# Layer 0 attention of a four-layer kernel: another order of the sequence tiles, a second place for turned tiles, and waits head by head

## The chip, the cores and the metric

The kernel is one program on one core of a Trainium2 chip. Its metric is the device time in microseconds (us) of that core. TensorE (PE) multiplies, VectorE (DVE), ScalarE (ACT) and GpSimd (POOL) do the rest, each from a queue of its own, in order, and the engines signal each other by semaphores.

## The reference

Four transformer layers run one after the other over x of shape (4, 1024, 128): B is 4 batches, T is 1024 positions, C is 128 channels. The change touches only the attention of layer 0, which has 16 heads in a latent space of 32:

```python
q_lat = q @ q2l_w.T + q2l_b; k_lat = k @ kv2l_w.T + kv2l_b; v_lat = v @ kv2l_w.T + kv2l_b
q_lat = q_lat * cos + _rotate_half(q_lat) * sin
k_lat = k_lat * cos + _rotate_half(k_lat) * sin
q_for_k = q_lat @ wqk_w.T + wqk_b
att = jnp.einsum('bhql,bhkl->bhqk', q_for_k, k_lat) * L ** (-0.5)
att = jnp.where(causal[None, None], att, -jnp.inf)
att = jax.nn.softmax(att, axis=-1)
y_lat = jnp.einsum('bhqk,bhkl->bhql', att, v_lat)
y = y_lat @ l2o_w.T + l2o_b
y = y.transpose(0, 2, 1, 3).reshape(B, T, C)
return y @ cproj_w.T + cproj_b
```

A query sees only the keys at or before it. Of 8 query tiles of 128 rows, tile r therefore works on r + 1 key tiles: tile 7 has eight times the work of tile 0.

## The kernel before

`latent_attention` goes through 4 batches of 4 groups, 16 groups in all, with 4 heads in a group. A group takes 8 steps, one for each query tile, in the order 0 to 7. All engines run one hand-written software pipeline over these steps, and run on from a group into the next one.

In step s, PE does this, in this order: `scores` of the tile two steps ahead (first chunk of up to 512 keys; four matmuls of 32 rows, one for each head, into four PSUM places `SCORES`); `values` of the tile of the step before (a product with the turned tiles `pT`, accumulated over the key tiles, and a small "spread" of the row scales); the first half of the `turn`s of this step's tile (a turn is four 128x128 transposes, one for each head, of the probabilities of one key tile); a `unit` of the next group's projections; the second chunk of scores, where the tile has more than 512 keys; the other turns; and a second unit. Twelve units make a group's q, k and v: `q`, `rq`, `k`, `rk`, `w` and `v` for each half of the sequence. They lie in steps 2 to 7, two in each.

DVE takes the row scales (`row_scale`, L956), moves the scores to SBUF with the mask and the running minimum (`evacuate`, L947 and L950), copies the output of `values` (`take_output`, L962) and reads the rotary units (L974). ACT takes the exponential (`exponential`, L1061) of the tile one step ahead, one instruction for each head over the whole row, and copies each turn to `pT` (`copy`, L1069), and reads the `w` and `v` units. Its order in a step is one head's exponential, the first half of the copies, two heads, a unit, the other copies, the fourth head, a unit. POOL adds the two parts of a rotation and multiplies the output by the row scales (`normalise`).

Turns and units share three PSUM banks in rotation (`RING`); a turn or unit waits until the entry three before it has been read. A turn of key tile 0 waits for the exponentials of all four heads of its tile. `scores` waits until DVE has evacuated all four heads of the chunk before, and DVE waits until all four heads' scores are there. At the start of the first group, two tiles of scores are made ahead. After the fourth group of a batch, `finish` makes the output projection and the residual. In the last group of a batch, `norm_ahead` turns the next batch's normalised input in steps 0 and 1, in the bank of `values`.

Of the kernel before, what the change touches and what calls it, by code (L numbers as in the profile page):

```python
# [19 lines left out]
P = 128  # L20
B, T, C = 4, 1024, 128
NT = T // P
# [685 lines left out]
def latent_attention(nc, t, norm, ahead):  # L708

    H, D, G = 4, LATENT_DIM, 4
    UNITS = [(kind, c) for c in range(NCH) for kind in ("q", "rq", "k", "rk", "w", "v")]
    NU = len(UNITS)
    UNITS_AT = {s: (2 * s - 4, 2 * s - 3) for s in range(2, NT)}
    SLOT_AT = [0, 5, 11, 18]
    ROOM = 26
    tag = "_L0"

    chunks = [(i, k, min((i + 1) * P, k + CHUNK)) for i in range(NT) for k in range(0, (i + 1) * P, CHUNK)]
    chunks_of = [[c for c, (j, _, _) in enumerate(chunks) if j == i] for i in range(NT)]
    NQ = len(chunks)
    turns = [(i, k) for i in range(NT) for k in range(i + 1)]
    turns_of = [[c for c, (j, _) in enumerate(turns) if j == i] for i in range(NT)]
    NTC = len(turns)

# [15 lines left out]
    with ExitStack() as ctx:  # L743
        adopt_norm(t, norm)
        open_sb(nc, ctx, t, **{
            "hT" + tag: ([P, T], F32), "qT" + tag: ([P, 2, T], F32), "kT" + tag: ([P, 2, T], F32),
            "vv" + tag: ([P, 2, NT, C], F32), "sc" + tag: ([P, H, ROOM * P], F32), "pT" + tag: ([P, NT * H, P], F32),
            "oT" + tag: ([P, G * T], F32), "mask" + tag: ([P, CHUNK], F32), "rope" + tag: ([P, 4, CHUNK], F32),
            "low" + tag: ([P, 4 * H], F32), "low0" + tag: ([P, 4 * H], F32),
            "rsum" + tag: ([P, 4 * H], F32), "rinv" + tag: ([P, 2 * H], F32), "oR" + tag: ([P, 2, 2 * P], F32), "att_out" + tag: ([P, C], F32),  # L750
# [18 lines left out]
        def await_unit_read(pe, n, u):  # L769
            kinds = ["wv".find(kind) >= 0 for kind, _ in UNITS[:u + 1]]  # L770
            if kinds[u]:
                pe.wait_ge(t.side_read, n * SIDE_UNITS + kinds.count(True))
            else:
                pe.wait_ge(t.rope_read, n * ROPE_UNITS + kinds.count(False))

        def bank_of(kind, c):
            return RING[place[kind, c] % 3]
# [22 lines left out]
        with nc.Block() as block:  # L800
            @block.tensor
            def _(pe):
# [13 lines left out]
                    mm.then_inc(t.unit_done, 1)  # L816

                def unit_ahead(n, g, u, next_b):
                    if u == 0 and next_b is not None:
                        pe.wait_ge(t.hT_ready, next_b * NCH + NCH)  # L820
                    await_bank(pe, n, "unit", u, True)
                    unit(n + 1, g, u, bank_of("unit", u))

                def scores(n, c, side):
                    i, k0, k1 = chunks[c]
                    if k0 == 0 and i in (0, 4):
                        await_unit_read(pe, n, UNITS.index(("w", i // 4)))
                        pe.wait_ge(t.rope_k, n * NCH + (i // 4 + 1))
                    pe.wait_ge(t.ev_done, n * (H * NQ) + (H * c + EV0))
                    for h in range(H):  # L830
                        mm = nc.tensor.matmul(SCORES[h][:, 0:k1 - k0], t.qT[quarter(h), side, i * P:(i + 1) * P],  # L831
                                              t.kT[quarter(h), side, k0:k1], start=True, stop=True)
                    mm.then_inc(t.qk_done, 1)

                def turn(n, c, units):
                    i, k = turns[c]
# [7 lines left out]

                def values(n, i, side, ahead=None):
                    pe.wait_ge(t.copied, n * NTC + (turns_of[i][-1] + 1 + CP0))
                    if i in (0, 4):
                        await_unit_read(pe, n, UNITS.index(("v", i // 4)))
# [3 lines left out]
                    for k in range(i + 1):  # L852
                        for h in range(H):
                            mm = nc.tensor.matmul(VALUES[quarter(h), 0:P], t.vv[:, side, k, quarter(h)],
                                                  t.pT[:, k * H + h, :], start=(k == 0), stop=(k == i))
# [17 lines left out]
                def start():  # L873
                    ln_tensor_transpose(nc, pe, t, 0)
                    wait_apart(pe, t.hT_ready, NCH)
                    for u in range(NU):
                        if u >= 4:
                            await_unit_read(pe, 0, u - 4)
                        unit(0, 0, u, SCORES[u % 4])
                    for u in range(NU - 4, NU):  # L880
                        await_unit_read(pe, 0, u)
                    scores(0, chunks_of[0][0], 0)
                    scores(0, chunks_of[1][0], 0)

                def group(n, g, side, first, last, next_b):
                    more = not last or next_b is not None
                    for s in range(NT):
                        early, u0, late, u1 = split(s)
                        if not more:
                            u0 = u1 = ()  # L890
                        m, i = at(n, s + 2)
                        qk = chunks_of[i] if s + 2 < NT or more else []
                        qk_side = side if s + 2 < NT else 1 - side
                        for c in qk[0:1]:
                            scores(m, c, qk_side)
                        normed = last and next_b is not None
# [40 lines left out]
            def _(dve):  # L937
                def evacuate(n, c):
                    i, k0, k1 = chunks[c]
                    wait_apart(dve, t.qk_done, n * NQ + (c + 1))  # L940
                    if k0:
                        wait_apart(dve, t.ev_done, n * (H * NQ) + (H * c + EV0))
                    for h in range(H):
                        r = (i % 4) * H + h
                        out, src = row(i, h, k0, k1), SCORES[h][:, 0:k1 - k0]
                        if k1 < (i + 1) * P:
# [49 lines left out]
                def start():  # L996
# [11 lines left out]
                    for i in range(2):  # L1008
                        evacuate(0, chunks_of[i][0])

                def group(n, g, side, first, last, next_b):
                    more = not last or next_b is not None
# [43 lines left out]
            @block.scalar  # L1056
            def _(act):
                def exponential(n, i, h):
                    r, w = (i % 4) * H + h, (i + 1) * P
# [5 lines left out]
                def copy(n, c):  # L1065
                    i, k = turns[c]
                    act.wait_ge(t.tr_done, n * NTC + (c + 1))
                    act.wait_ge(t.pv_done, n * NT + (i - 1 + PV0 + 0))
                    nc.scalar.copy(t.pT[:, k * H:(k + 1) * H, :],  # L1069
                                   bank_of("turn", c).rearrange("p (j c) -> p j c", c=P)).then_inc(t.copied, 1)  # L1070

                def unit(n, u, side, ps):
# [48 lines left out]
            def _(pool):  # L1121
# [9 lines left out]

                def normalise(n, g, i):
                    pool.wait_ge(t.oR_done, n * NT + (i + 1 + OR0))
                    at0 = g * T + i * P
# [1425 lines left out]
```

## Time and profile before

| | |
|---|---|
| median of 3 runs | 4353.37 us (4352.77 to 4357.56) |
| the profiled execution | 4355.18 us, its span 4353.2 us |
| PE busy over the span | 4027.4 us, 93% |
| DVE busy | 2658.4 us, 61% |
| ACT busy | 2652.4 us, 61% |
| POOL busy | 250.7 us, 6% |
| a window of 55.68 us, one group of layer 0 | PE 51.25, ACT 44.78, DVE 37.96, POOL 10.65 us busy |

The last row is one group of the stage that is changed. The profile models the ends of matmuls, so that the distance from one start to the next tells more than a duration.

### The profile page before, as it was taken

How to read it: one execution, taken by the hardware profiler on the slowest of the kernel's cores; microseconds unless marked ns; L12 is line 12 of the kernel's file. 1: busy time of each engine (PE TensorE's matmuls, PEld its weight loads, DVE VectorE, ACT ScalarE, POOL GpSimd, SP SyncE). 2: the span in 40 equal slices, each digit the busy share in tenths (PEclk: the TensorE clock that was granted, in tenths of full speed). 3: DMA queues.
4: the chain of work that ended last, by engine and by line, in shares of the span. 5: the costliest groups of instructions: out<-in, count | busy, mean ns of one | idle time of the engine just before them, and what ended most of it. 6: DMA issues, size and time to landing. Idle time of an engine off the chain costs nothing. (4 is left out here: it accounts for less than half of the span.)

```text
span 4353.2 us, 82728 instructions
## 1 busy us (share of the span) xinstructions
PE 4027.4 (93%) x30810; PEld 2654.5 (61%) x30810; DVE 2658.4 (61%) x9101; ACT 2652.4 (61%) x5906; POOL 250.7 (6%) x296
## 2 busy tenths in 40 slices
PE   6999999998986999999999999999869999999997
PEld 4665565656753677775666666666636565655655
DVE  5666666564554422226767767677677767677676
ACT  1777777784334333337767767677547667676674
POOL 0111111110013000000000000000000000000000
PEclk7999999999998999999999999999989999999998
DMA  2000000001000000000000000000000000000000
GB/s 75 2 2 2 2 2 2 2 2 50 1 1 0 1 1 1 1 1 27 7 7 7 7 7 7 7 7 6 1 6 8 7 7 7 7 8 7 7 7 20
DMA packets 22130, 35.23 MB, mean 8 GB/s; under 512 B 4314, under 2 KB 18531, under 8 KB 21219
## 3 DMA queue, kind: packets, MB, share of 16 engines
q1 hardware_dynamic: 21730, 29.94, 2.2%
q8 instruction: 246, 4.03, 0.4%
q14 instruction: 154, 1.25, 0.1%
HBM read 27.84 MB, written 2.10 MB: 7 GB/s over the span
## 5 line engine op out<-in xcount | busy, mean ns | idle before, releaser
L597 ACT COPY pT_L<-ps_t 128x512 f32<-128x512 f32 (+1 forms) x1280 | 644.3, 546 | 638.4 <-PE ps_t L392 633.6
L589 ACT ACTIVATE sc_L<-sc_L,low_L 128x128 f32<-128x128 f32 (+7 forms) x1024 | 797.2, 780 | 23.2 <-DVE low_L L490 19.7
L392 PE MATMUL ps_t<-ident,sc_L 128*128 128x128 f32 x4608 | 662.2, 280 | 40.4 <-DVE sc_L L500 22.2
L392 PEld LDWEIGHTS ps_t<-ident,sc_L 128*128 128x128 f32 x4608 | 504.7, 141 | 296.8 <-issue 182.6
L381 PE MATMUL ps_s<-kT_L,qT_L 64*128 64x512 f32 (+3 forms) x3072 | 644.1, 521 | 4.2 <-DVE sc_L L484 1.7
L405 PE MATMUL ps_o<-pT_L,vv_L 128*64 128x256 f32 (+1 forms) x5120 | 554.5, 363 | 4.9 <-DVE oT_L L504 4.9
L500 DVE TENSOR_SCALAR sc_L<-sc_L,rinv_L 128x128 f32<-128x128 f32 (+7 forms) x1024 | 486.1, 517 | 18.3
L405 PEld LDWEIGHTS ps_o<-pT_L,vv_L 128*64 128x64 f32 x5120 | 347.8, 137 | 235.3 <-issue 41.8
L381 PEld LDWEIGHTS ps_s<-kT_L,qT_L 64*128 64x128 f32 x3072 | 248.7, 185 | 289.8 <-issue 170.5
L490 DVE CUSTOM_DVE_ANT_0 sc_L<-ps_s,mask_L 128x128 f32<-128x128 f32 (+3 forms) x512 | 230.5, 488 | 298.7 <-PE ps_s L381 298.7
L484 DVE TENSOR_SCALAR_CACHE_REDUCE sc_L<-ps_s 128x512 f32<-128x512 f32 x512 | 332.2, 686 | 125.2 <-PE ps_s L381 125.2
L1061 ACT ACTIVATE sc_L<-sc_L,low_L 128x896 f32<-128x896 f32 (+7 forms) x512 | 398.8, 790 | 1.8 <-DVE low_L L950 1.8
L1213 ACT ACTIVATE hid_F<-ps_s,b_cols 128x512 f32<-128x512 f32 x256 | 175.9, 687 | 279.2 <-PE ps_s L1889 272.3
L2070 DVE SCALAR_TENSOR_TENSOR acc_F<-ps_o,gate,acc_F 128x128 f32<-128x128 f32 x256 | 72.1, 344 | 355.1 <-PE ps_o L1903 355.0
L490 DVE CUSTOM_DVE_ANT_0 sc_L<-ps_s,mask_L,low_L 128x128 f32<-128x128 f32 (+3 forms) x512 | 261.2, 547 | 39.9 <-DVE sc_L L484 39.8
L1069 ACT COPY pT_L<-ps_t 128x512 f32<-128x512 f32 x384 | 217.5, 602 | 104.7 <-PE ps_t L841 103.3
L1903 PEld LDWEIGHTS ps_o<-f_w,hid_F 128*128 128x128 f32 x2048 | 238.5, 192 | 29.7 <-issue 29.7
L1903 PE MATMUL ps_o<-f_w,hid_F 128*128 128x128 f32 x2048 | 238.8, 275 | 0.0
L362 PE MATMUL ps_o<-hT_L,wbuf_L 128*128 128x512 f32 x432 | 226.6, 606 | 12.5 <-DVE vv_L L510 12.5
L841 PE MATMUL ps_t<-ident,sc_L 128*128 128x128 f32 x1536 | 223.1, 280 | 10.8 <-ACT qT_L L1078 4.8
L1889 PE MATMUL ps_s<-g_hT,f_w 128*128 128x512 f32 x512 | 231.0, 594 | 0.0
L831 PE MATMUL ps_s<-kT_L,qT_L 32*128 32x512 f32 (+3 forms) x1536 | 181.4, 541 | 42.7 <-DVE low_L L950 36.5
(334 smaller groups left out, 5435.2 us busy)
## 6 DMA issues: line engine op xcount, KB each, us to landing
wbuf_L<-in_wqkv SPq DMA_DIRECT2D x64, 192.0 KB, 2.3
f_w<-in_f_w SPq DMA_DIRECT2D x2, 2304.0 KB, 11.9
f_w<-in_f_w SPq DMA_DIRECT2D x2, 1024.0 KB, 6.5
out_x<-x SPq DMA_DIRECT2D x4, 512.0 KB, 3.2
wmod<-in_wmod SPq DMA_DIRECT2D x1, 1536.0 KB, 6.9
w_out<-in_w_out SPq DMA_DIRECT2D x2, 512.0 KB, 4.5
cos<-in_cos SPq DMA_DIRECT2D x1, 512.0 KB, 4.4
sin<-in_sin SPq DMA_DIRECT2D x1, 512.0 KB, 5.4
```

The costliest lines, as they stand in the source:

```text
L362: mm = nc.tensor.matmul(ps, t.wbuf[:, w:w + C], t.hT[:, c * CHUNK:(c + 1) * CHUNK], start=True, stop=True)
L381: mm = nc.tensor.matmul(SCORES[c % 2][h][:, 0:k1 - k0], t.qT[half(h), side, i * P:(i + 1) * P], t.kT[half(h), kv_side(n), k0:k1], start=Tr ...
L392: mm = nc.tensor.transpose(TURNED[c % 2][:, (q * H + h) * P:(q * H + h + 1) * P], t.sc[:, i % SLOTS, h, (k + q) * P:(k + q + 1) * P], t.id ...
L405: mm = nc.tensor.matmul(VALUES[half(h), q0:2 * P], t.vv[:, kv_side(n), k, half(h)], t.pT[:, j % 2, k * H + h, q0:2 * P], start=(k == 0), s ...
L484: nc.vector.tensor_scalar(out, src, 0.0, 3e38, ALU.add, ALU.min, accum_out=t.low0[:, r:r + 1])\
L490: nc.vector.tensor_tensor_reduce(out, src, t.mask[:, CHUNK - (k1 - k0):CHUNK], 1.0, before, ALU.add, ALU.min, t.low[:, r:r + 1]).then_inc( ...
L500: nc.vector.tensor_scalar(row, row, t.rinv[:, at0 + h:at0 + h + 1], None, ALU.mult).then_inc(t.norm_done, 1)
L589: nc.scalar.activation(t.sc[:, i % SLOTS, h, 0:w], t.sc[:, i % SLOTS, h, 0:w], ACT.Exp, bias=t.low[:, r:r + 1], scale=-1.0, accum_out=t.rs ...
L597: nc.scalar.copy(t.pT[:, i // 2 % 2, k * H:(k + m) * H, (i % 2) * P:(i % 2 + 1) * P], TURNED[c % 2][:, 0:m * H * P].rearrange("p (j c) -> ...
L1061: nc.scalar.activation(row(i, h, 0, w), row(i, h, 0, w), ACT.Exp, bias=t.low[:, r:r + 1], scale=-1.0, accum_out=t.rsum[:, r:r + 1])\
L1889: nc.tensor.matmul(t.ps_h[f], t.f1_w1[:, e, f * P:(f + 1) * P], t.g_hT[:, c * CHUNK:(c + 1) * CHUNK], start=True, stop=True).then_inc(t.h_ ...
L1903: mm = nc.tensor.matmul(t.ps_y[u % 2][:, j * C:(j + 1) * C], t.hid[:, u % 2, f, j * P:(j + 1) * P], t.f1_w2[:, e, f, :], start=(f == 0), s ...
```

## The change

The tiles come in the order 3, 4, 2, 5, 1, 6, 0, 7. `pT` grows from 8 to 12 places for key tiles: tiles at even steps use places 0 to 3, those at odd steps 4 to 11. The turns of the first half come ahead of `values`. The `v` units come last in the order of units, and units lie in steps 1 to 6. PE's scores and DVE's evacuation wait, and PE signals, head by head. At the start the two tiles made ahead are 3 and 4. The places of the score rows in SBUF shrink from 26 to 22 tiles. No arithmetic is added or dropped.

```diff
-    UNITS = [(kind, c) for c in range(NCH) for kind in ("q", "rq", "k", "rk", "w", "v")]
+    ROWS = [3, 4, 2, 5, 1, 6, 0, 7]
+    UNITS = [(kind, c) for c in range(NCH) for kind in ("q", "rq", "k", "rk", "w")] + [("v", c) for c in range(NCH)]
-    UNITS_AT = {s: (2 * s - 4, 2 * s - 3) for s in range(2, NT)}
-    SLOT_AT = [0, 5, 11, 18]
-    ROOM = 26
+    UNITS_AT = {s: (2 * s - 2, 2 * s - 1) for s in range(1, NT - 1)}
+    SLOT_AT = [0, 4, 11, 14]
+    ROOM = 22
-    chunks = [(i, k, min((i + 1) * P, k + CHUNK)) for i in range(NT) for k in range(0, (i + 1) * P, CHUNK)]
+    chunks = [(i, k, min((r + 1) * P, k + CHUNK)) for i, r in enumerate(ROWS) for k in range(0, (r + 1) * P, CHUNK)]
-    turns = [(i, k) for i in range(NT) for k in range(i + 1)]
+    turns = [(i, k) for i, r in enumerate(ROWS) for k in range(r + 1)]
...
+        def turned(i, k):
+
+            return (i % 2 * NT // 2 + k) * H
...
-                    pe.wait_ge(t.ev_done, n * (H * NQ) + (H * c + EV0))
                     for h in range(H):
-                        mm = nc.tensor.matmul(SCORES[h][:, 0:k1 - k0], t.qT[quarter(h), side, i * P:(i + 1) * P],
-                                              t.kT[quarter(h), side, k0:k1], start=True, stop=True)
-                    mm.then_inc(t.qk_done, 1)
+                        pe.wait_ge(t.ev_done, (n * NQ + c - 1) * H + (h + 1 + EV0))
+                        nc.tensor.matmul(SCORES[h][:, 0:k1 - k0], t.qT[quarter(h), side, ROWS[i] * P:(ROWS[i] + 1) * P],
+                                         t.kT[quarter(h), side, k0:k1], start=True, stop=True).then_inc(t.qk_done, 1)
...
-                    scores(0, chunks_of[0][0], 0)
-                    scores(0, chunks_of[1][0], 0)
+                    for c in chunks_of[0] + chunks_of[1]:
+                        scores(0, c, 0)
...
+                        if first and s == 0:
+                            pe.wait_ge(t.scaled_done, n * 2 + SC0)
+                        for c in early:
+                            turn(n, c, more)
                         if s >= 1:
                             values(n, s - 1, side, next_b * NCH + s if normed and s < 3 else None)
                         elif not first:
                             values(n - 1, NT - 1, 1 - side)
-                        if first and s == 0:
-                            pe.wait_ge(t.scaled_done, n * 2 + SC0)
-                        for c in early:
-                            turn(n, c, more)
                         if normed and s < 2:
                             norm_ahead(n, next_b, s)
...
-                    wait_apart(dve, t.qk_done, n * NQ + (c + 1))
                     if k0:
                         wait_apart(dve, t.ev_done, n * (H * NQ) + (H * c + EV0))
                     for h in range(H):
+                        wait_apart(dve, t.qk_done, (n * NQ + c) * H + (h + 1))
```

## Rows read from the trace of the kernel before

**Rows 1.** Windows: length, busy us of each engine, granted PE clock (1.00 is full).

```profile
206.19:261.87 55.68, 51.25 (x630) 33.18 (x629) 37.96 (x144) 44.78 (x106) 10.65 (x14) 1.00 0.01 2
971.00:1024.20 53.20, 41.57 (x585) 29.84 (x576) 24.71 (x92) 40.64 (x90) 3.65 (x8) 0.94 0.01 2
```

**Rows 2.** Timeline of DVE: tile 0's row scale in groups 1 to 4.

```profile
154.33 0.17 DVE L956 RECIPROCAL rinv_L<-rsum_L 128x4 f32<-128x4 f32 x1
...
209.63 0.17 DVE L956 RECIPROCAL rinv_L<-rsum_L 128x4 f32<-128x4 f32 x1
...
266.87 0.17 DVE L956 RECIPROCAL rinv_L<-rsum_L 128x4 f32<-128x4 f32 x1
...
333.46 0.17 DVE L956 RECIPROCAL rinv_L<-rsum_L 128x4 f32<-128x4 f32 x1
```

**Rows 3.** Timeline of PE in group 2: start, us, operation, count [idle before].

```profile
207.05 1.95 PE L854 MATMUL ps_o<-pT_L,vv_L 128*32 128x128 f32 x64
208.82 0.40 PE L860 MATMUL ps_o<-ident,rinv_L 128*32 128x128 f32 x8
209.15 0.66 PE L841 MATMUL ps_t<-ident,sc_L 128*128 128x128 f32 x4
209.74 1.14 PE L831 MATMUL ps_s<-kT_L,qT_L 32*128 32x512 f32 x8
210.81 0.43 PE L854 MATMUL ps_o<-pT_L,vv_L 128*32 128x128 f32 x8
...
222.23 0.66 PE L841 MATMUL ps_o<-ident,sc_L 128*128 128x128 f32 x4
222.72 0.60 PE L841 MATMUL ps_t<-ident,sc_L 128*128 128x128 f32 x4
223.16 1.02 PE L815 MATMUL ps_t<-hT_L,w_lat 128*128 128x512 f32 x2
224.11 0.71 PE L831 MATMUL ps_s<-kT_L,qT_L 32*128 32x256 f32 x8
...
244.46 0.50 PE L831 MATMUL ps_s<-kT_L,qT_L 32*128 32x128 f32 x8 [0.82 <-DVE low_L L950]
244.89 1.52 PE L854 MATMUL ps_o<-pT_L,vv_L 128*32 128x128 f32 x48
```

**Rows 4.** The same timeline: places where PE waited.

```profile
211.96 0.66 PE L841 MATMUL ps_t<-ident,sc_L 128*128 128x128 f32 x4 [0.51 <-ACT sc_L L1061]
...
213.78 1.14 PE L831 MATMUL ps_s<-kT_L,qT_L 32*128 32x512 f32 x8 [0.72 <-DVE low_L L950]
...
252.09 1.13 PE L815 MATMUL ps_t<-hT_L,w_lat 128*128 128x512 f32 x2 [1.08 <-ACT pT_L L1069]
```

**Rows 5.** Timeline of ACT in group 2.

```profile
202.60 0.43 ACT L1061 ACTIVATE sc_L<-sc_L,low_L 128x128 f32<-128x128 f32 x1
...
203.00 0.42 ACT L1061 ACTIVATE sc_L<-sc_L,low_L 128x128 f32<-128x128 f32 x1
...
250.31 1.17 ACT L1061 ACTIVATE sc_L<-sc_L,low_L 128x1024 f32<-128x1024 f32 x1
...
251.44 0.60 ACT L1069 COPY pT_L<-ps_t 128x512 f32<-128x512 f32 x1
251.91 0.62 ACT L1069 COPY pT_L<-ps_o 128x512 f32<-128x512 f32 x1
```

**Rows 6.** Timeline of DVE in group 2, across a wait.

```profile
215.44 0.16 DVE L956 RECIPROCAL rinv_L<-rsum_L 128x4 f32<-128x4 f32 x1
215.51 0.66 DVE L947 TENSOR_SCALAR_CACHE_REDUCE sc_L<-ps_s 128x512 f32<-128x512 f32 x1
...
216.10 0.68 DVE L947 TENSOR_SCALAR_CACHE_REDUCE sc_L<-ps_s 128x512 f32<-128x512 f32 x1
```

**Rows 7.** Timeline of PE at the first scores, a batch's finish, the last group.

```profile
89.47 0.50 PE L831 MATMUL ps_s<-kT_L,qT_L 32*128 32x128 f32 x8 [0.94 <-ACT vv_L L1081]
...
322.38 7.56 PE L930 MATMUL ps_o<-w_out_lat,oT_L 128*128 128x128 f32 x64 [1.13 <-POOL oT_L L1135]
...
1013.43 3.21 PE L854 MATMUL ps_o<-pT_L,vv_L 128*32 128x128 f32 x56 [2.61 <-ACT pT_L L1069]
```

More of the change, by code:

```diff
@@ L746, in latent_attention @@
             "hT" + tag: ([P, T], F32), "qT" + tag: ([P, 2, T], F32), "kT" + tag: ([P, 2, T], F32),
-            "vv" + tag: ([P, 2, NT, C], F32), "sc" + tag: ([P, H, ROOM * P], F32), "pT" + tag: ([P, NT * H, P], F32),
+            "vv" + tag: ([P, 2, NT, C], F32), "sc" + tag: ([P, H, ROOM * P], F32), "pT" + tag: ([P, (NT // 2 + NT) * H, P], F32),
             "oT" + tag: ([P, G * T], F32), "mask" + tag: ([P, CHUNK], F32), "rope" + tag: ([P, 4, CHUNK], F32),
@@ L818, in unit_ahead @@
                 def unit_ahead(n, g, u, next_b):
-                    if u == 0 and next_b is not None:
-                        pe.wait_ge(t.hT_ready, next_b * NCH + NCH)
+                    if UNITS[u][0] == "q" and next_b is not None:
+                        pe.wait_ge(t.hT_ready, next_b * NCH + UNITS[u][1] + 1)
                     await_bank(pe, n, "unit", u, True)
@@ L825, in scores @@
                     i, k0, k1 = chunks[c]
-                    if k0 == 0 and i in (0, 4):
-                        await_unit_read(pe, n, UNITS.index(("w", i // 4)))
-                        pe.wait_ge(t.rope_k, n * NCH + (i // 4 + 1))
-                    pe.wait_ge(t.ev_done, n * (H * NQ) + (H * c + EV0))
+                    if k0 == 0 and i < NCH:
+                        await_unit_read(pe, n, UNITS.index(("w", i)))
+                        pe.wait_ge(t.rope_k, n * NCH + (i + 1))
                     for h in range(H):
-                        mm = nc.tensor.matmul(SCORES[h][:, 0:k1 - k0], t.qT[quarter(h), side, i * P:(i + 1) * P],
-                                              t.kT[quarter(h), side, k0:k1], start=True, stop=True)
-                    mm.then_inc(t.qk_done, 1)
+                        pe.wait_ge(t.ev_done, (n * NQ + c - 1) * H + (h + 1 + EV0))
+                        nc.tensor.matmul(SCORES[h][:, 0:k1 - k0], t.qT[quarter(h), side, ROWS[i] * P:(ROWS[i] + 1) * P],
+                                         t.kT[quarter(h), side, k0:k1], start=True, stop=True).then_inc(t.qk_done, 1)
                 def turn(n, c, units):
@@ L846, in values @@
                     pe.wait_ge(t.copied, n * NTC + (turns_of[i][-1] + 1 + CP0))
-                    if i in (0, 4):
-                        await_unit_read(pe, n, UNITS.index(("v", i // 4)))
+                    if i < NCH:
+                        await_unit_read(pe, n, UNITS.index(("v", i)))
                     pe.wait_ge(t.oR_done, n * NT + (i + OR0))
@@ L851, in values @@
                         pe.wait_ge(t.hT_ready, ahead)
-                    for k in range(i + 1):
+                    for k in range(ROWS[i] + 1):
                         for h in range(H):
                             mm = nc.tensor.matmul(VALUES[quarter(h), 0:P], t.vv[:, side, k, quarter(h)],
-                                                  t.pT[:, k * H + h, :], start=(k == 0), stop=(k == i))
+                                                  t.pT[:, turned(i, k) + h, :], start=(k == 0), stop=(k == ROWS[i]))
                     mm.then_inc(t.pv_done, 1)
@@ L943, in evacuate @@
                     for h in range(H):
+                        wait_apart(dve, t.qk_done, (n * NQ + c) * H + (h + 1))
                         r = (i % 4) * H + h
                         out, src = row(i, h, k0, k1), SCORES[h][:, 0:k1 - k0]
-                        if k1 < (i + 1) * P:
+                        if k1 < (ROWS[i] + 1) * P:
                             nc.vector.tensor_scalar(out, src, 0.0, 3e38, ALU.add, ALU.min, accum_out=t.low0[:, r:r + 1])\
@@ L1007, in start @@
                     dve.wait_ge(t.mask_here, 1)
-                    for i in range(2):
-                        evacuate(0, chunks_of[i][0])
+                    for c in chunks_of[0] + chunks_of[1]:
+                        evacuate(0, c)
                 def group(n, g, side, first, last, next_b):
@@ L1058, in exponential @@
                 def exponential(n, i, h):
-                    r, w = (i % 4) * H + h, (i + 1) * P
+                    r, w = (i % 4) * H + h, (ROWS[i] + 1) * P
                     act.wait_ge(t.ev_done, n * (H * NQ) + (H * chunks_of[i][-1] + h + 1 + EV0))
@@ L1068, in copy @@
                     act.wait_ge(t.pv_done, n * NT + (i - 1 + PV0 + 0))
-                    nc.scalar.copy(t.pT[:, k * H:(k + 1) * H, :],
+                    nc.scalar.copy(t.pT[:, turned(i, k):turned(i, k) + H, :],
                                    bank_of("turn", c).rearrange("p (j c) -> p j c", c=P)).then_inc(t.copied, 1)
@@ L1133, in normalise @@
                     pool.wait_ge(t.oR_done, n * NT + (i + 1 + OR0))
-                    at0 = g * T + i * P
+                    at0 = g * T + ROWS[i] * P
                     nc.gpsimd.tensor_tensor(t.oT[:, at0:at0 + P], t.oR[:, i % 2, 0:P], t.oR[:, i % 2, P:2 * P], ALU.mult)\
```

## The prediction

> **What bounds the kernel now.** I began with the page's table of busy time: PE is busy 93% of the span, and the change touches only layer 0's attention, from about 70 to 1024 us. The windows show what one group costs there: in 55.68 us PE is busy 51.25, ACT 44.78, DVE 37.96, at full clock (1.00, the level of 2.4 GHz) [rows 1]. So PE is nearest to the bound, ACT next, and the question is how much of PE's time is work. The timeline answers it better than busy time, since starts lie closer than durations say. The row scale of tile 0 comes at 154.33, 209.63, 266.87 and 333.46 [rows 2]: a plain group takes 55.3 us, one that is followed by the next batch's norm 57.24, one with a batch's finish 66.6.
>
> PE's costs are distances of starts [rows 3]. A turn takes 0.49 us first in a run and 0.44 behind another, so 0.46; values take 1.77 for eight key tiles, 0.22 each, and the spread 0.33; a scores chunk takes 1.07 at 512 keys and 0.43 at 128, so 0.22 + 0.213 for each key tile; a unit takes 0.95. A group is then 36 turns 16.6, 36 key tiles of values 7.9, eight spreads 2.6, twelve chunks of scores with 36 key tiles 10.3, twelve units 11.4: 48.8 us. Of 55.3 us, 6.5 are waits. That is all that a reordering can win in a group.
>
> The waits have three kinds [rows 3, 4]: for the exponential of the fourth head (0.51), for DVE's evacuation of the chunk before (0.72, 0.82), and for ACT's copies to free a bank (1.08). The reader is to see where they lie. Tile 7's four exponentials fall in the step with tile 6's seven copies, and steps 0 and 1 hold almost no turns. ACT's costs are 0.40 for an exponential of 128 columns, 1.13 for 1024, so about 0.40 + 0.105 for each further key tile, and 0.47 for a copy [rows 5]; I add 0.57 for a w unit and 0.48 for a v unit, near the copy. By these, ACT's work by step is 2.4, 3.4, ... up to 8.5 us in step 6, while PE's goes from about 2.5 in step 1 to about 8 in steps 5 and 7.
>
> **The change part by part.** The new order: ACT's steps become 5.2, 4.8, 5.1, 5.4, 5.1, 5.5, 6.0 and 6.7 us (for step 0, tile 4's exponentials 4 x 0.82 and four copies; the others likewise). PE's become 4.8, 7.2, 5.4, 7.6, 4.9, 8.1, 5.6, 5.7. The work is the same, and ACT now stays below PE in most steps. What is left is the latency from one engine to the other at the seams. I went through a group in this order, step by step, with these costs, 0.2 us from PE's last matmul to its reader and 0.15 back (the copy of 251.44 ends at 252.04 and PE's unit starts at 252.09 [rows 4, 5], so the second may be less).
>
> The early turns of a step wait for the fourth head's exponential, which on ACT stands behind the last copy of the step before. Before, scores and values covered this. Now values come behind the turns, and the cover is the last unit and the scores. Behind the last turn of a step ACT needs 0.2 + 0.47 + the exponential + 0.15. In step 0 (tile 3, exponential 0.72, a copy that waits in line 0.1) that is 1.7 against scores of tile 2 of 0.86, no unit there: a wait of 0.8. In step 1 (tile 4, 0.82) it is 1.7 against scores of 1.07, no unit in step 0: 0.6. In all other steps a unit and the scores cover 1.4 to 2.1 us against 1.4 to 2.0: nothing, within 0.1.
>
> Scores behind a long evacuation: DVE takes about 0.6 us a head at 512 keys [rows 6], 0.67 with the mask. Step 6's scores stand 2.4 us (three turns and a unit) behind tile 7's second chunk, whose four heads need 0.3 + 2.7; the last head's matmuls then run alone, 0.96: a wait of 0.75. Step 7's second chunk: 0.4, and 0.3 at the bank ring. Steps 2 and 4: 0.2 each. The sum of waits is 0.8 + 0.6 + 0.75 + 0.7 + 0.4 = 3.3 us. With 0.3 for v and w units that are somewhat longer than 0.95, a plain group is 48.8 + 3.3 + 0.3 = 52.4, or 2.9 less. The values of step 0 (2.1 us of work) are now a cover for ACT's two middle heads. Banks: in the pass every ring entry has been read 0.1 us or more before it is wanted, except one in step 7.
>
> The turned tiles' second place costs nothing: the copies wait for the values two tiles back, which are over by then. Without it the early turns could not stand ahead.
>
> Waits head by head: they add three waits and three signals for a chunk on PE, three waits with a semaphore instruction on DVE. On DVE the row scale of 215.44 lasts 0.16 and the evacuation behind its wait starts at 215.51 [rows 6], so a fulfilled wait costs nothing. On PE, values of 244.89 stand behind three waits and start as soon as the scores' own 0.43 are over [rows 3]. No row shows a wait between matmuls that share the array by row groups. From below I take nothing; from above, 0.1 a wait, the excess of a chunk's fixed 0.22 over the spread's 0.12: 36 x 0.1 = 3.6 a group. The stream keeps its order and no reader is needed between fulfilled waits, so it is nearest to the first; I take 0, which a real cost would bring up to 58 us for 16 groups.
>
> The Trainium skill (TensorE: Matmul & The Clock Gate, "The cost: per-tile semaphore tail") says of such tiles that each increment adds to the tail, about 26 ns, and that one on the last is enough. By that rule, an estimate, three more on twelve chunks of 16 groups make 36 x 0.026 x 16 = 15 us, and the sum would be 4328 instead of 4313. No run here shows it yet.
>
> The units a step earlier, v last: all are read before the scores and values that want them; hidden by the turns. The norm ahead (three batches) now follows values directly, so each of its two halves waits for DVE's copy of the output, 0.8: 2.4 for both with the work, against 57.24 - 55.3 = 1.94, of which some is other work of DVE; I take +0.9 a batch, 2.5 in all. The third group of a batch has the next norm's work on DVE, 2.1 us of it ahead of tile 7's evacuation: +0.4 each, 1.6 in all. The finish stays near 11: 66.6 - 55.3 = 11.3, of which the projection is 7.56 [rows 2, 7]. At the start, tiles 3 and 4 need 12 head evacuations of 0.6 (eight) and 0.3 (four) instead of eight of 0.2 to 0.35, from 89.47 on or 1 us later [rows 7]: +4.3. The last group makes no units; it took about 52.8 us with PE at 0.94 of the clock and ACT busy 40.64 [rows 1], with single waits of 2.6 [rows 7]. In the new order ACT has 34 us from step 1 on and seldom waits for tile 7's long row; I reckon 46 us, bounds 42 and 50, so 6.8 less.
>
> The sum: 15 groups x -2.9 = -43.5; +2.5 +1.6 +4.3 -6.8 gives -41.9. Against the profiled execution's own 4355.2 (span 4353.2 and 2.0 around it) that is 4313. That execution lies 1.8 above the median of the runs, inside their spread.
>
> **The rivals.** (A) The changes of place work, but waits and signals inside the row groups cost 0.03 to 0.1 each, or the seams wait a little longer: 1 to 2 us more a group, 4329 to 4345. For it: nothing shows such a wait as free; against it: those between other matmuls are. (B) The seams eat all: without the values as cover, each of the eight early turns waits 0.8 us for the fourth exponential as in step 0, instead of two. That is 6.4 us of waits from this alone, with the other waits 8.3, a group of 57.4: +2.1 x 15 and +8.4 elsewhere, about 4395, slower. It decides once the mean wait of the eight seams is over 0.5 (6.2 of waits in all, less 1.9 of the other kinds, by 8). For it: the 0.51 of [rows 4] with scores and values ahead; against it: there the exponentials had been kept by a nearly empty step. (C) The heads' matmuls no longer share the array: a chunk of 512 takes 4 x 0.95 instead of 1.07, 2.7 more, nine such a group: 24 us x 16, about 4700. Only a wait that drains the array would do that; the rows show none. (D) The gain is mostly bought back and the change does not show: 4345 to 4362. (E) The long evacuations start earlier than I reckon and hide all but step 0 and 1: 51 us a group, about 4292.
>
> **How the numbers follow.** My forecast, 4300 to 4328, has 0.57; A 0.17; E 0.09; D 0.08; B 0.08; C 0.01. The likeliest time is 4313. The range from 4293 to 4339 leaves out half of A's far end, D, B, C and a part of E, some 0.2. About 0.2%, 9 us, is what a measurement tells from no change. Faster by more: 0.57 + 0.17 + 0.09 = 0.83; within: 0.08; slower: 0.09.
>
> **What would show it.** The distance of row scales from one plain group to the next falls from 55.3 to about 52.4. PE waits for L1061 of 0.6 to 0.8 us stand ahead of the first turns of tiles 3 and 4 and nearly none elsewhere; ahead of tile 3's scores stands a wait for L950 of some 0.5 to 0.8; waits of bank copies (L1069) of 1 us are gone. Scores of 512 keys still take 1.07 start to start; at 1.2 or more A holds, near 3.8 C. If all seams show waits for L1061, B holds. The prediction would be wrong above all through DVE, if its evacuations fall behind by half a microsecond more in steps 5 to 7.

## The result

The changed kernel took 4319.17 us (median of 4 runs, 4316.13 to 4322.43) against 4353.41 before: 0.992 of the time, 95% interval 0.9904 to 0.9936. A second set of runs on another chip gave 0.9916 (0.9902 to 0.9929), 4317.62 against 4354.89. It is 34 us faster; forecast were 4313 and a range of 4293 to 4339. The profiled span fell from 4353.2 to 4320.4 us.

The windows of the changed kernel: a plain group (from tile 3's first turn to the next group's), and the last group.

```profile
152.92:206.38 53.46, 52.08 (x628) 33.92 (x628) 34.75 (x123) 45.29 (x105) 8.78 (x12) 1.00 0.01 2
941.80:990.30 48.50, 41.70 (x632) 31.71 (x632) 22.15 (x88) 40.20 (x92) 3.65 (x8) 0.96 0.01 2
```

A plain group takes 53.46 us where it took 55.3 [rows 2]. PE is busy 52.1 of them, ACT 45.3. PE's busy time is no less than before [rows 1], although no work is added, because it counts heads that trickle behind a wait. Only distances of starts tell work from waits here. Now PE's timeline in the same group, in the order of the new steps.

```profile
152.92 1.09 PE L846 MATMUL ps_t<-ident,sc_L 128*128 128x128 f32 x8 [0.66 <-ACT sc_L L1066]
153.95 1.95 PE L859 MATMUL ps_o<-pT_L,vv_L 128*32 128x128 f32 x64
155.72 0.40 PE L865 MATMUL ps_o<-ident,rinv_L 128*32 128x128 f32 x8
...
157.07 1.14 PE L837 MATMUL ps_s<-kT_L,qT_L 32*128 32x512 f32 x8
158.69 0.66 PE L846 MATMUL ps_t<-ident,sc_L 128*128 128x128 f32 x4 [0.47 <-ACT sc_L L1066]
...
161.04 0.40 PE L865 MATMUL ps_o<-ident,rinv_L 128*32 128x128 f32 x8
161.37 1.12 PE L821 MATMUL ps_t<-hT_L,w_lat 128*128 128x512 f32 x2
162.43 0.71 PE L837 MATMUL ps_s<-kT_L,qT_L 32*128 32x256 f32 x8
...
192.03 1.79 PE L837 MATMUL ps_s<-kT_L,qT_L 32*128 32x512 f32 x8
193.75 0.65 PE L846 MATMUL ps_t<-ident,sc_L 128*128 128x128 f32 x4
194.34 1.74 PE L859 MATMUL ps_o<-pT_L,vv_L 128*32 128x128 f32 x56
...
202.02 0.54 PE L837 MATMUL ps_s<-kT_L,qT_L 32*128 32x128 f32 x8
202.49 0.66 PE L846 MATMUL ps_o<-ident,sc_L 128*128 128x128 f32 x4
```

The reader sees three things. The waits for ACT's exponential stand ahead of the first turns of tiles 3 (0.66) and 4 (0.47), and nowhere else in the group; the waits of [rows 4] are gone, and one of 0.19 for a copy is left in step 7 (150.75, not shown). Tile 3's scores, at 192.03, take 1.72 us to the next start instead of 1.07: that is the wait behind tile 7's evacuation, 0.65, and the busy time hides it, since the heads trickle. And a turn takes 0.59 us between scores and values (193.75 to 194.34), a unit 1.06 between the spread and scores (161.37 to 162.43), longer than the prices taken from [rows 3]; more of this below.

### The profile page after: what moved, and what is told of

It is laid out like the page before. It is cut to its first block and busy times, and to the rows that moved or that the text cites. A ratio compares the mean times of both kernels' runs of the same rounds, so it can differ in the third digit from the quotient of the medians.

```text
span 4320.4 us, 83310 instructions
## 1 busy us (share of the span) xinstructions
PE 4043.7 (94%) x30810; PEld 2665.9 (62%) x30810; DVE 2668.3 (62%) x9101; ACT 2662.2 (62%) x5906; POOL 251.1 (6%) x296
## 2 busy tenths in 40 slices
DMA packets 22133, 35.26 MB, mean 8 GB/s; under 512 B 4313, under 2 KB 18530, under 8 KB 21218
## 5 line engine op out<-in xcount | busy, mean ns | idle before, releaser
L589 ACT ACTIVATE sc_L<-sc_L,low_L 128x128 f32<-128x128 f32 (+7 forms) x1024 | 797.0, 780 | 24.2 <-DVE low_L L490 20.6
L392 PEld LDWEIGHTS ps_t<-ident,sc_L 128*128 128x128 f32 x4608 | 504.0, 141 | 296.6 <-issue 181.3
L1066 ACT ACTIVATE sc_L<-sc_L,low_L 128x128 f32<-128x128 f32 (+7 forms) x512 | 397.6, 788 | 4.6 <-DVE low_L L955 4.6
L846 PEld LDWEIGHTS ps_t<-ident,sc_L 128*128 128x128 f32 x1472 | 164.9, 142 | 116.1 <-ACT sc_L L1066 82.5
```

The lines of the kernel that those rows point to most:

```text
L392: mm = nc.tensor.transpose(TURNED[c % 2][:, (q * H + h) * P:(q * H + h + 1) * P], t.sc[:, i % SLOTS, h, (k + q) * P:(k + q + 1) * P], t.id ...
L589: nc.scalar.activation(t.sc[:, i % SLOTS, h, 0:w], t.sc[:, i % SLOTS, h, 0:w], ACT.Exp, bias=t.low[:, r:r + 1], scale=-1.0, accum_out=t.rs ...
L846: mm = nc.tensor.transpose(bank_of("turn", c)[:, h * P:(h + 1) * P], row(i, h, k * P, (k + 1) * P), t.ident[:, :])
```

## Experiments: one part undone at a time

All were timed against the kernel before on their own chip; there the changed kernel, at 0.9916 to 0.992, would be at 4320 to 4322. A ratio's interval is about 0.0015 to either side, 6 to 7 us, so for smaller differences between two kernels the period of a group in the trace is the better witness. Four kernels undo parts or move a unit.

**Waits once for a chunk.** In `scores` one wait ahead of the four heads and one signal behind them, in `evacuate` likewise:

```diff
+                    pe.wait_ge(t.ev_done, n * (H * NQ) + (H * c + EV0))
                     for h in range(H):
-                        pe.wait_ge(t.ev_done, (n * NQ + c - 1) * H + (h + 1 + EV0))
-                        nc.tensor.matmul(...).then_inc(t.qk_done, 1)
+                        mm = nc.tensor.matmul(...)
+                    mm.then_inc(t.qk_done, 1)
```

> The changed kernel with one part undone: scores and evacuation wait and signal once for a chunk of four heads, as before the change. Theory (waits head by head cost nothing on PE and win little): the chunk behind tile 7's long evacuation starts its first heads later, and DVE starts each chunk some 0.1 us later, so a group gets 0.1 to 0.5 us longer, 4320 to 4328 against the changed kernel's 4319; a chunk of 512 keys takes 1.07 us start to start in both. Rival (each extra signal adds some 0.026 us to a chunk's tail, or each wait up to 0.1): without them a group gets 1 to 3.6 us shorter, 4262 to 4304.

Measured: 4331.77 us, 0.9946 (0.9932 to 0.9959), about 11 us slower than the changed kernel. The head waits are worth some 10 us net, beyond the 4320 to 4328 that I expected, and the rival, by which this kernel would have been faster than the changed one, is refuted. PE's timeline of this kernel:

```profile
168.59 0.71 PE L837 MATMUL ps_s<-kT_L,qT_L 32*128 32x256 f32 x8 [0.21 <-DVE low_L L956]
...
182.21 0.50 PE L837 MATMUL ps_s<-kT_L,qT_L 32*128 32x128 f32 x8 [0.24 <-DVE low_L L956]
...
194.53 1.09 PE L818 MATMUL ps_t<-rope_L,wqk_bd 128*128 128x512 f32 x2
196.48 1.14 PE L837 MATMUL ps_s<-kT_L,qT_L 32*128 32x512 f32 x8 [0.86 <-ACT qT_L L1084]
197.56 0.66 PE L847 MATMUL ps_t<-ident,sc_L 128*128 128x128 f32 x4
```

And DVE's first evacuation of tile 3, in this kernel:

```profile
197.84 0.69 DVE L956 CUSTOM_DVE_ANT_0 sc_L<-ps_s,mask_L 128x512 f32<-128x512 f32 x1 [1.41 <-PE ps_s L837]
```

The same of the changed kernel:

```profile
193.34 0.69 DVE L955 CUSTOM_DVE_ANT_0 sc_L<-ps_s,mask_L 128x512 f32<-128x512 f32 x1 [0.60 <-PE ps_s L837]
```

From the last unit to the turn behind tile 3's scores PE needs 3.03 us here (194.53 to 197.56); with head waits it is 2.75 in the changed kernel (191.00, not shown, to 193.75). The 0.86 is put down to ACT, but by order the scores wait for DVE there: its last evacuation of tile 7 starts at 195.58 and takes 0.75, and PE goes on at 196.48. DVE stands idle 1.41 us instead of 0.60. This place makes 0.28 of the 0.46 us by which a group is longer (53.92). The wait of 0.24 at 182.21 makes the other 0.18: from the unit ahead of it to the turn behind the scores PE takes 1.76 here and 1.58 in the changed kernel. The wait of 0.21 at 168.59 costs nothing, since the changed kernel spends the same 1.88 us there, hidden in busy time.

**Values ahead of the first turns.** The block of `values` moved back ahead of the loop over `early`:

```diff
-                        for c in early:
-                            turn(n, c, more)
                         if s >= 1:
                             values(n, s - 1, side, ...)
                         elif not first:
                             values(n - 1, NT - 1, 1 - side)
+                        for c in early:
+                            turn(n, c, more)
```

> The changed kernel with one part undone: values of the tile before come ahead of a step's first turns again; order, units and head waits stay. Theory (turns first win by letting ACT copy while PE multiplies values, and lose a little at the seams of tiles 3 and 4): the waits for the fourth exponential at tile 3 vanish, but PE waits about 1.1 us in step 1 and about 1.4 in step 7, where ACT's whole step lies behind the first turn; with the rest a group gets about 1.3 us longer, so 4335 to 4345. Rival (the new order alone brings the gain, and turns first is a loss for want of cover): 4300 to 4318.

Measured: 4337.88 us, 0.9955 (0.9941 to 0.9968), 17 us above the changed kernel. All waits of a group that PE's timeline names:

```profile
146.17 0.66 PE L846 MATMUL ps_t<-ident,sc_L 128*128 128x128 f32 x4 [1.13 <-ACT sc_L L1066]
151.19 0.66 PE L846 MATMUL ps_o<-ident,sc_L 128*128 128x128 f32 x4 [0.80 <-ACT pT_L L1074]
159.16 1.08 PE L859 MATMUL ps_o<-pT_L,vv_L 128*32 128x128 f32 x32 [1.35 <-ACT pT_L L1074]
185.70 0.66 PE L846 MATMUL ps_t<-ident,sc_L 128*128 128x128 f32 x4 [0.17 <-ACT sc_L L1066]
```

The wait at tile 3's first turn is gone. Step 7 waits 1.13 ahead of tile 7's first turn and 0.80 behind it, where about 1.4 was expected. In step 1 PE waits 1.35 (1.1 expected) for the copies ahead of values rather than for the exponential: the same chain of ACT, met one instruction earlier. The group takes 54.69 us (146.17 to the same row at 200.86), 1.2 more. The rival falls.

**The order of tiles undone.** `ROWS = list(range(NT))`, with the score places of before, one set of turned tiles and values first:

> Tiles in the order 0 to 7 with one set of places for turned tiles and values ahead of the first turns, as before the change; what is left of the change are the waits head by head and the units in steps 1 to 6 with v last. Theory (the order of tiles is what balances ACT against PE): little of the gain is left, a group of 54.5 to 55.5 us, 4340 to 4355. Rival (the gain came from the waits head by head and from units in the nearly empty step 1): 4315 to 4330, near the changed kernel.

Measured: 4353.28 us, 0.9991 (0.9982 to 1.0), at the upper edge of the theory's range. Head waits and earlier units are worth almost nothing without the order and the turns first. Set against the kernel with values first, which differs in the order and the places that go with it, the order is worth 0.36%, some 15 us. Where these lie is told by the distances between the starts of tile 7's values, from one group to the next. A batch has a first group, a second and a third (in the third DVE makes the next batch's norm), and a fourth in which PE turns the norm; the last column but one holds a finish and the first group behind it.

| kernel | second group | third | fourth | finish and first | last group |
|---|---|---|---|---|---|
| before | 55.30 to 55.66 | 55.67 to 56.00 | 56.36 to 56.70 | 67.79 to 67.89 | 52.80 |
| order undone | 55.07 to 55.44 | 56.82 to 56.84 | 57.79 to 59.49 | 66.31 to 66.32 | 49.16 |
| only the order (below) | 55.13 to 55.15 | 56.94 to 56.96 | 55.50 to 55.51 | 65.01 to 65.02 | 49.38 |
| values first | 54.50 to 54.85 | 56.47 to 56.48 | 54.88 | 64.37 to 64.56 | 50.19 |
| waits once for a chunk | 53.90 to 53.92 | 54.53 to 54.55 | 54.25 to 54.26 | 66.37 to 67.91 | 44.07 |
| changed | 53.28 to 53.63 | 53.44 to 53.45 | 53.62 | 65.75 to 67.49 | 45.37 |

In a plain (second) group the order is worth 0.6 us between the second row and the fourth, and 0.2 between the first row and the third. Some 12 of its 15 us lie in the three fourth groups, where PE turns the norm. What shortens a plain group is the turns first: 1.2 us, with head waits or without. That holds in the new order; turns first in the old order were not run, so how much of the 1.2 needs the new order is open.

**The last v unit at the end of step 7.** Step 6 keeps v0; `UNITS_AT` is written out.

> The changed kernel with the last v unit moved from the end of step 6 to the end of step 7. Theory (a seam waits for want of cover): the wait ahead of tile 3's first turn (0.66 in each group) vanishes, since a unit of 1.08 us stands ahead of it; in exchange step 6 is 1.08 shorter on PE, less than ACT's four exponentials of tile 7, and a wait of about 0.6 appears ahead of tile 7's first turn. Sum near nothing, and up to 1 us won at each finish: 4313 to 4322. Rival (PE's waits there are not set by ACT's last exponential): both rows stay as they are.

Measured: 4318.74 us, 0.991 (0.9895 to 0.9925). The waits named in one period of PE's timeline:

```profile
145.72 1.09 PE L852 MATMUL ps_t<-ident,sc_L 128*128 128x128 f32 x8 [0.74 <-ACT sc_L L1072]
150.40 0.65 PE L852 MATMUL ps_t<-ident,sc_L 128*128 128x128 f32 x4 [0.23 <-ACT pT_L L1080]
158.60 0.66 PE L852 MATMUL ps_t<-ident,sc_L 128*128 128x128 f32 x4 [0.47 <-ACT sc_L L1072]
199.11 1.09 PE L852 MATMUL ps_t<-ident,sc_L 128*128 128x128 f32 x8 [0.74 <-ACT sc_L L1072]
```

The wait at tile 3 is gone, one of 0.74 has come at tile 7, and the period is 53.39 instead of 53.46. A unit is a cover that can be moved; the sum of cover stays.

## Experiments: do the parts add, and can the seams be closed

**Only the order.** The first two edits together, so that of the change there remain the order, the places that go with it, and the units' steps.

> The kernel before with the new order of tiles and its units (in steps 1 to 6, v last), but values ahead of the first turns and waits once for a chunk, as before the change. Theory (three parts that add up: turns first were worth 16 us and head waits 10 us): 0.6 of a per cent above the changed kernel's time, so 0.998 of the time of before, some 4348. Rival (the two are worth something only together with each other, so each alone takes all): 0.9955, as with values first and head waits kept. Second rival (the order alone is worth nothing): 1.000 or more.

Measured: 4348.2 us, 0.9981 (0.9972 to 0.999). The 8 us do not come from the plain group, which gains 0.2 (table above), but from the finish, the fourth and the last group, and the third is longer than before. In the new order the two parts add, as the theory has it: from 0.9981 with neither, each one alone gives 0.9946 (turns first) and 0.9955 (head waits), and both 0.9916 to 0.992.

**Units spread over all steps.**

```diff
-    UNITS_AT = {s: (2 * s - 2, 2 * s - 1) for s in range(1, NT - 1)}
+    UNITS_AT = {0: (None, 0), 1: (1, 2), 2: (3, 4), 3: (5, 6), 4: (7, 8), 5: (None, 9), 6: (10, None), 7: (None, 11)}
...
```

> The changed kernel with its twelve units spread so that one stands at the end of step 7 and one at the end of step 0: q0 at the end of step 0, two in each of steps 1 to 4, w1 at the end of step 5, v0 in step 6, v1 at the end of step 7. Theory (seams wait for want of cover): the waits ahead of tile 3's and tile 4's first turns (0.66 and 0.47) vanish, tile 7's appears with 0.74 as with the last v moved alone, and with one unit less in step 5 the second chunk of tile 7 waits for the evacuation of the first by 0.2 to 0.4: a group 0 to 0.6 us shorter, 0.989 to 0.992 of before. Rival (PE is bound by its own work there): no wait vanishes without another of its size, 0.992 or more.

Measured: 4317.66 us, 0.9908 (0.9893 to 0.9923), inside the theory's range but less than its groups promise. A plain group falls to 52.65 us (149.10 to 201.75 in its timeline), 0.8 less: the waits at tiles 3 and 4 are gone, and 0.74 stands at tile 7 (197.06), as the theory has it. The group in which DVE makes the next norm grows, though: 56.04 between two values of tile 7. PE's timeline there shows it, and those of DVE and POOL just ahead.

```profile
239.13 0.42 PE L871 MATMUL ps_o<-ident,rinv_L 128*32 128x128 f32 x8 [0.37 <-DVE rinv_L L967]
239.71 2.95 PE L843 MATMUL ps_s<-kT_L,qT_L 32*128 32x512 f32 x8 [0.16 <-DVE sc_L L958]
242.60 1.89 PE L852 MATMUL ps_t<-ident,sc_L 128*128 128x128 f32 x8
```

```profile
235.89 3.10 DVE L127 TENSOR_SCALAR xn<-x,ln_mv,ln_rs 128x128 f32<-128x128 f32 x8
236.15 1.30 DVE L127 TENSOR_SCALAR xn<-x,ln_mv,ln_rs 128x128 f32<-128x128 f32 x1
236.05 1.31 POOL L1140 TENSOR_TENSOR kT_L<-rope_L 128x512 f32<-128x512 f32 x1 [2.19 <-DVE rope_L L985]
```

And the windows around it, with the granted clock (the last number but two):

```profile
239.70:242.60 2.90, 2.89 (x9) 1.17 (x9) 2.90 (x10) 0.00 (x1) 0.46 (x1) 1.00 0.00 0
242.60:247.60 5.00, 5.00 (x23) 3.19 (x22) 2.05 (x7) 3.05 (x7) 0.00 (x0) 0.66 0.00 0
```

Tile 7's second chunk trickles over 2.9 us behind DVE, which has 3.1 us of norm work ahead of the first chunk's evacuation, and one unit less stands between. (The second DVE row is one of the eight of the first, seen in a narrower window.) Those eight last 2.14 in the changed kernel: here one of them takes 1.30 where the median is 0.34, and it ends at 237.45, with POOL's sum of a rotation, which ran from 236.05 to 237.36. All four batches show the same meeting and the same 3.10, so some 1 us of the delay is DVE's instruction beside POOL's, brought together by the moved units. PE counts as busy, but starts nine instructions in 2.9 us, and then the granted clock is 0.66 over 5 us, that is, partly at the lower of its two levels (1.2 GHz): two turns, which last 1.04 to 1.09 elsewhere, last 1.89. One such event in each of four batches (56.0 in two, 57.6 in two), 2.6 to 4.2 us above the changed kernel's own 53.45, is the loss.

**The first unit ahead of values.** Only PE's order changes:

```diff
                         for c in early:
                             turn(n, c, more)
+                        for u in u0:
+                            unit_ahead(n, (g + 1) % G, u, next_b if last else None)
                         if s >= 1:
                             values(n, s - 1, side, ...)
...
-                        for u in u0:
-                            unit_ahead(n, (g + 1) % G, u, next_b if last else None)
```

> The changed kernel with the first unit of a step ahead of values instead of behind. Theory (what made the work of a group longer than I had summed is the change of PE's shape: a turn takes 0.53 to 0.59 us ahead of values or scores against 0.44 ahead of a unit, and a unit 1.06 behind the spread against 0.95 behind a turn): six turns ahead of values fall to 0.44 and six units to 0.95, some 0.6 to 1.2 us less in a group, 0.988 to 0.990 of before. Rival (the longer distances are the waits of the following instruction, for copies, and not a change of shape): the distances move to other rows and the group stays at 53.4, 0.992.

Measured: 4312.92 us, 0.99 (0.9885 to 0.9915), some 7 us faster than the changed kernel by the ratios, whose intervals overlap; the stage's last values of tile 7 start at 980.41, against 988.15 and 986.67 in the two profiled executions of the changed kernel. That is the near end of the theory. PE's timeline:

```profile
158.94 0.60 PE L846 MATMUL ps_t<-ident,sc_L 128*128 128x128 f32 x4
159.37 1.09 PE L821 MATMUL ps_t<-hT_L,w_lat 128*128 128x512 f32 x2
160.39 1.08 PE L859 MATMUL ps_o<-pT_L,vv_L 128*32 128x128 f32 x32
161.29 0.40 PE L865 MATMUL ps_o<-ident,rinv_L 128*32 128x128 f32 x8
161.62 0.71 PE L837 MATMUL ps_s<-kT_L,qT_L 32*128 32x256 f32 x8
```

The last turn takes 0.43 ahead of the unit, the unit 1.02, and the spread goes over into scores in 0.33; both of these are narrow (scores use 32 rows, the spread 32 columns). Before the edit the turn cost 0.53 (ahead of values) and the unit 1.06 (between spread and scores). The period is 52.85 (152.24 to 205.09), 0.6 less. Summed over a plain group, the turns take 17.2 us instead of 17.9, and the twelve units 12.0 in both. So the half of the theory on turns holds, and the half on units (back to 0.95) does not.

**Both edits.**

> Both of the two edits: units spread over steps 0 to 7, and the first unit ahead of values. Theory (they act on different rows): the gains add, 0.985 to 0.989 of before. Rival (ACT, at 45 to 46 us busy of 53, becomes the bound at the seams): no more than the better of the two.

Measured: 4314.99 us, 0.9904 (0.9888 to 0.9919). Its plain groups are down to 52.17 (148.87 to 201.04), 1.3 less, so there the gains of 0.6 and 0.8 nearly add, but the groups in which DVE makes the norm (55.7 to 57.3, and 54.2 in the last batch, against 53.2 with the second edit alone) take them back, and the time is no better than that of the second edit alone. The theory's range is missed; the rival names the right outcome, but the loss lies in those four groups and not in ACT at the seams.

**The changed kernel again, as a control.**

> The changed kernel itself, beside the two below on one chip, so that they and the first group of experiments can be set against it: 0.991 to 0.993 of before.

Measured: 0.9916, as expected.

**The fourth head's exponential earlier in step 0.** On top of the unit ahead of values, on ACT:

```diff
-                        for h in heads[1:3]:
+                        for h in heads[1:4 if s == 0 else 3]:
...
-                        for h in heads[3:4]:
+                        for h in heads[3:4] if s else ():
```

> First unit ahead of values (as in the experiment before), and on ACT the fourth head's exponential of step 0 ahead of the second half of the copies. Theory (the wait ahead of tile 4's first turn is ACT's chain: last copy, fourth exponential): the wait of 0.47 vanishes, since the exponential now runs while PE multiplies tile 7's values; the copies that come later are wanted only a step later. About 0.5 us less in each of 16 groups, 0.988 to 0.9885 of before, against 0.990 without it. Rival (ACT is as a whole the bound of steps 7 and 0): the wait turns up at another turn, 0.990.

Measured: 4304.62 us, 0.9884 (0.9869 to 0.9899), in the middle of what the theory gave, and 8 us below the kernel with the unit ahead of values, which ran on another chip. PE's timeline at the place:

```profile
152.36 1.09 PE L846 MATMUL ps_t<-ident,sc_L 128*128 128x128 f32 x8 [0.66 <-ACT sc_L L1066]
...
156.51 1.14 PE L837 MATMUL ps_s<-kT_L,qT_L 32*128 32x512 f32 x8
157.58 0.66 PE L846 MATMUL ps_t<-ident,sc_L 128*128 128x128 f32 x4
```

Tile 4's first turn now follows the scores after 1.07 us, without a wait; the 0.66 at tile 3 is as it was. The period is 52.29 (152.36 to 204.65), 0.56 less. That the wait was ACT's chain of last copy and fourth exponential is shown by this.

**And v1 at the end of step 7.**

> As the one above, with the last v unit at the end of step 7. Theory: it covers tile 3's first turn and each finish, and uncovers tile 7's, as before: within 0.1% of the one above. Rival: the uncovered seam costs more now that the rest of PE's step is shorter, 0.2% slower than the one above.

Measured: 4302.53 us, 0.9879 (0.9864 to 0.9895), within 0.1% of the one above. It is the fastest kernel here, 52 us below the kernel before and 15 below the changed one on the same chip.

## Why the prediction was right

**The bound.** PE bounds a group: in every experiment the period moved by waits and distances that PE's timeline shows. That its waits were all there was to win does not hold: an edit that removes no wait to speak of, the unit ahead of values, took 0.6 us off a group.

**Waits of a plain group.** Forecast were 3.3 us in named places. Measured, by distances of starts less the costs of [rows 3]: 0.73 at tile 3 (0.8 forecast), 0.55 at tile 4 (0.6), 0.65 at tile 3's scores (0.75), 0.7 in step 7 (0.7), 0.27 and 0.13 in steps 2 and 4 (0.2 each): 3.0. Here the prediction was right in place and size.

**Work of a plain group.** Here the size was off: the term of 48.8 us, with 0.3 added for units. Taken from the period, 53.46 less 3.0 of waits is 50.4, so 1.3 more. The price list was short in the kernel before already. Between its values of tile 7 at 151.75 and 207.05, PE's timeline names 4.05 us of waits, and the other distances come to 51.25: turns 17.5 instead of 16.6, units 12.6 instead of 11.4, the rest as priced within 0.2. The prediction had taken all of 55.3 - 48.8 = 6.5 for waits. In the changed kernel the named waits are 1.3, and the other distances 52.1, of which 1.7 are the trickling heads and the copies of step 7 that I count as waits above. A turn was priced at 0.46 and a unit at 0.95 from rows with favourable neighbours, although [rows 3] itself has a turn of 0.59 between spread and scores (209.15 to 209.74). That is why a plain group gained 1.85 and not 2.9: what could be won was less than 6.5.

**The other terms.** The starts of tile 7's values cut the stage into groups. Of the first batch, the kernel before:

```profile
151.75 1.96 PE L854 MATMUL ps_o<-pT_L,vv_L 128*32 128x128 f32 x64
...
262.72 1.95 PE L854 MATMUL ps_o<-pT_L,vv_L 128*32 128x128 f32 x64
270.36 0.63 PE L870 MATMUL ps_o<-ident,xn 128*128 128x128 f32 x4 [2.03 <-issue]
319.09 1.95 PE L854 MATMUL ps_o<-pT_L,vv_L 128*32 128x128 f32 x64
386.88 1.95 PE L854 MATMUL ps_o<-pT_L,vv_L 128*32 128x128 f32 x64
```

The changed kernel:

```profile
207.40 1.95 PE L859 MATMUL ps_o<-pT_L,vv_L 128*32 128x128 f32 x64
260.85 1.95 PE L859 MATMUL ps_o<-pT_L,vv_L 128*32 128x128 f32 x64
270.00 0.63 PE L875 MATMUL ps_o<-ident,xn 128*128 128x128 f32 x4 [0.59 <-issue]
314.47 1.95 PE L859 MATMUL ps_o<-pT_L,vv_L 128*32 128x128 f32 x64 [0.80 <-ACT pT_L L1074]
331.67 0.66 PE L846 MATMUL ps_t<-ident,sc_L 128*128 128x128 f32 x4 [1.56 <-ACT sc_L L1066]
381.78 1.95 PE L859 MATMUL ps_o<-pT_L,vv_L 128*32 128x128 f32 x64
```

| part of the stage | forecast, us | measured, us |
|---|---|---|
| up to the first group's tile 7 (start and one group) | 4.3 - 2.9 = +1.4 | +2.2 |
| four second groups | -11.6 | -7.9 |
| four third groups (DVE's norm, +0.4 each forecast) | -10.0 | -9.2 |
| three fourth groups (norm turned, +2.5 forecast) | -6.2 | -8.6 |
| three finishes, each with a first group | -8.7 | -2.9 |
| last group | -6.8 | -7.4 |
| sum | -41.9 | -33.9 |

The stage ends at 990.3 instead of 1024.2 [rows 1], which is the same 33.9. The start and the last group were right within 1 us. DVE's norm and the norm turned on PE, for which 4.1 us had been added, cost nothing beside the plain group's gain, and gave some more: the wait ahead of the norm's second half fell from 2.03 to 0.59. The finishes are the largest miss. "The finish stays near 11" did not hold: two of the three stretches gained 0.3 and 0.5 us and one 2.1 (its granted clock was 1.00, that of the other two 0.97, as in all three before), where a plain group's 2.9 had been put. A wait of 1.56 stands there ahead of tile 4's first turn, 1.1 more than in a plain group; the rest is not taken apart. So the miss of 8 us is the price list's and the finishes', less 2.4 won back in the fourth groups by no merit of the forecast.

**Waits head by head.** I took their cost as nothing, with 3.6 a group as the upper end. Scores of 512 keys still take 1.07 start to start where nothing waits (156.51 to 157.58 in the kernel with the earlier exponential), and 1.07 to 1.08 with one signal a chunk, so no row group lost its concurrency, and the rivals A by this mechanism and C are refuted. What was not priced apart is their gain, some 10 us; the forecast's walk through a group had them in place. The rule of the Trainium skill (TensorE: Matmul & The Clock Gate, "The cost: per-tile semaphore tail"), by which the further signals would have made 15 us, is not borne out here: no added tail shows in the distance between chunks, and the kernel with one signal a chunk was 11 us slower.

**The seams.** Rival B needed a mean wait of more than 0.5 over the eight first turns. Two had one, 0.66 and 0.47, a mean of 0.14. But the mechanism was real: take the unit away ahead of a first turn and it waits (tile 7's in the kernel with v1 late, 0.74), unless ACT's chain is shortened instead (tile 4's with the earlier exponential).

## What to carry to other kernels

In a pipeline of three engines with unequal tiles, pairing large with small ones is not enough by itself. Here the order with its units gave 8 us, none of it to speak of in the plain group; with the head waits beside it 19, with the turns first 25, and with both 34 to 37. The producer's work (the turns) has to come early enough for the next engine to use the balance. Then look at the seams, where the consumer's first operation waits for the last of a chain, and give each a cover: an exponential moved ahead of copies that nobody wants yet took 0.56 us off a group for two edited lines.

Hold a price list against a whole period before you call the remainder waits. Here the remainder was 6.5 us and the timeline names 4.05. And when units or copies are moved, see which instructions of the other engines they bring together: one DVE instruction beside one of POOL took 1.30 us instead of 0.34, and the time that the spread units had won was lost again.

## What was unexpected of the hardware

At full clock, the distance from a turn (four matmuls over the full array) to the next start depends on both neighbours. It is 0.43 or 0.44 us between full-array matmuls, 0.49 behind scores or the spread, which use 32 rows or 32 columns, 0.53 ahead of scores or values, and 0.59 between two narrow ones. Each narrow neighbour adds its part, and most turns of the kernel before fit it. A unit of the changed kernel is less regular:

```profile
168.35 1.12 PE L821 MATMUL ps_t<-hT_L,w_lat 128*128 128x512 f32 x2
169.31 0.60 PE L846 MATMUL ps_o<-ident,sc_L 128*128 128x128 f32 x4
```

It takes 1.05 or 1.06 between spread and scores, but 0.96 or 0.97 between spread and turn, as here, and 0.95 to 1.03 between turn and scores. So being behind the spread does not make a unit long by itself. Going from one narrow kind to the other (spread to scores) took 0.33, no more than the spread ahead of anything else. What in the array causes it, the runs do not show.

A PE that counts as busy over 2.9 us with nine instructions was followed by a lower granted clock, 0.66 over the next 5 us.

A DVE instruction of the norm took 1.30 us instead of 0.34 in each of four batches, where it started 0.1 us behind an instruction of POOL of 1.31 us, and ended 0.1 us behind it. The runs show the coincidence in two kernels (units spread, both edits), in all four batches of each; where POOL's instruction ended within 0.2 us of the norm's start, as in the changed kernel, the eight took 2.14.
